# Attention on one core: causal masks added by 64-row products on each head's own rows instead of products with the whole array

## The edit

Both masks are built by products on 64 rows, on the half of the head that they belong to. A 128 x 128 mask has rank too high for 64 rows, so it is added in two halves of 64 columns. For each half there is a selector (`mask_rows`, 64 x 128) that sends each of the 64 contraction rows to the output rows which get that row's pattern, and the pattern (`query_mask` or `key_mask`, 64 rows by 64 columns, repeated for each block). The triangle needs 63 of the contraction rows, and the one left over serves the 64 output rows that are wholly masked in this half (or there is none of these). A diagonal fill gets two products of 4 x 64 = 256 columns in place of one of 512. A group of scores gets four (two halves, two heads in turn) of 64 or 128 columns in place of two of 128 or 256. All constants come in one array by one DMA (0.39 MB in place of two of 0.07 MB each), and ACT makes six bf16 copies at the start in place of three. The order of all other work, the buffers and the waits are as before.

```diff
--- before.py
+++ after.py
@@ -578,8 +578,10 @@
-                    if where == "diagonal":
-                        mm = pe.matmul(bank[:, :], ident16[:, :], causal16[:, :, :].rearrange("p b c -> p (b c)"),
+                    for side in range(2 if where == "diagonal" else 0):
+                        rows = slice(h * ROWS, (h + 1) * ROWS)
+                        mm = pe.matmul(bank[:, :].rearrange("p (b s c) -> p s b c", s=2, c=ROWS)[:, side, :, :],
+                                       mask_rows[rows, 0, side, :], query_mask[rows, side, :, :],
                                        start=False, stop=True, skip_group_check=True)
                     mm.then_inc(s["fill_ready"], 1)
@@ -602,10 +604,12 @@
-                    for h in range(2 if diag else 0):
-                        over = score[:, h, 0:len(pairs) * w].rearrange("p (i w) -> p i w", w=w)[:, :, 0:P]
-                        mm = pe.matmul(over, ident16[:, :], anticausal16[:, 0:len(pairs), :],
-                                       start=False, stop=True, skip_group_check=True)
+                    for side in range(2 if diag else 0):
+                        for h in range(2):
+                            rows = slice(h * ROWS, (h + 1) * ROWS)
+                            over = score[:, h, 0:len(pairs) * w].rearrange("p (i w) -> p i w", w=w)
+                            mm = pe.matmul(over[:, :, side * ROWS:(side + 1) * ROWS], mask_rows[rows, 1, side, :],
+                                           key_mask[rows, side, 0:len(pairs), :], start=False, stop=True, skip_group_check=True)
                     mm.then_inc(s["scores_ready"], 1)
@@ -735,8 +739,11 @@
                 act.copy(ident16[:, :], ident[:, :])
-                act.copy(causal16[:, :, :], causal[:, :].unsqueeze(1).to_broadcast([P, QC // P, P]))
-                act.copy(anticausal16[:, :, :], anticausal[:, :].unsqueeze(1).to_broadcast([P, 2, P]))
+                act.copy(mask_rows[:, :, :, :], masks[:, :, 0:2 * P].rearrange("p k (s m) -> p k s m", s=2))
+                for side in range(2):
+                    cut = slice(2 * P + side * ROWS, 2 * P + (side + 1) * ROWS)
+                    act.copy(query_mask[:, side, :, :], masks[:, 0, cut].unsqueeze(1).to_broadcast([P, QC // P, ROWS]))
+                    act.copy(key_mask[:, side, :, :], masks[:, 1, cut].unsqueeze(1).to_broadcast([P, 2, ROWS]))
@@ -2416,8 +2423,8 @@
-                causal, anticausal = sba("causal", [P, P]), sba("anticausal", [P, P])
-                causal16, anticausal16 = sba("causal16", [P, QC // P, P], BF16), sba("anticausal16", [P, 2, P], BF16)
+                masks, mask_rows = sba("masks", [P, 2, 3 * P]), sba("mask_rows", [P, 2, 2, P], BF16)
+                query_mask, key_mask = sba("query_mask", [P, 2, QC // P, ROWS], BF16), sba("key_mask", [P, 2, 2, ROWS], BF16)
@@ -2434,7 +2441,7 @@
-                        (causal[:, :], d["causal"]), (anticausal[:, :], d["anticausal"]),
+                        (masks[:, :, :], d["masks"].rearrange("p (k c) -> p k c", k=2)),
@@ -2505,6 +2512,11 @@
+    k, m, near = p[:, None] % ROWS, col, col[:, 0:ROWS]
+    below, above, own, last = m == k, m - ROWS == k, near > k, ROWS - 1
+    masks = np.concatenate([
+        below, above & (k < last) | (m < ROWS) & (k == last), NEG * own, NEG * (own | (k == last)),
+        below & (k > 0) | (m >= ROWS) & (k == 0), above, NEG * ((near < k) | (k == 0)), NEG * (near < k)], 1)
```

More of the change, by code:

```diff
@@ L490, in ring_place, with attention_phase @@
     return ring_count(by_scalar, u) + (1 + sum(in_ring(e) and (e[0] == "shift") == by_scalar for e in ev[:n]))
-def attention_phase(nc, ident, causal, anticausal, ident16, causal16, anticausal16, abias, shift0, qparts, kparts, v, qrows16, qt, kt,
+def attention_phase(nc, ident, masks, ident16, mask_rows, query_mask, key_mask, abias, shift0, qparts, kparts, v, qrows16, qt, kt,
                     stack_loaded, attn):
@@ L2445, in two_blocks_program @@
                                 chunks, weights, start_loaded, later)
-                attention_phase(nc, ident, causal, anticausal, ident16, causal16, anticausal16, abias, shift0, qparts, kparts, v, qrows16,
+                attention_phase(nc, ident, masks, ident16, mask_rows, query_mask, key_mask, abias, shift0, qparts, kparts, v, qrows16,
                                 qt, kt, stack_loaded, attn)
@@ L2514, in shape_constants @@
     consts = dict(
-        ident=np.eye(P), causal=np.where(col <= row, 0, NEG), anticausal=np.where(row <= col, 0, NEG),
+        ident=np.eye(P), masks=masks,
         abias=abias, shift0=np.tile(shift0, (P, 1)), krows=np.tile(krows, (2, 1)), qflags=np.tile(qflags, (2, 2)),
```

## The computation

```python
def _L0_attn_ref(hidden_states, W_attn, b_attn, W_proj, b_proj):
    ...
    q, k, v = jnp.split(qkv, 3, axis=-1)             # B, S, E = 2, 1024, 256; H, D = 32, 8
    ...
    scores = jnp.einsum('bhqd,bhkd->bhqk', q, k) / jnp.sqrt(jnp.float32(D))
    rows = jnp.arange(S)[:, None]
    cols = jnp.arange(S)[None, :]
    causal = cols <= rows
    scores = jnp.where(causal, scores, jnp.float32(MASKED_BIAS))
    alibi = jnp.where(causal, (cols - rows).astype(scores.dtype), 0.0)
    scores = scores + alibi * m
    probs = jax.nn.softmax(scores, axis=-1)
    attn = jnp.einsum('bhqk,bhkd->bhqd', probs, v)
```

## The kernel as it stood

| | |
|---|---|
| median of three runs | 1333.31 us |
| span of the profiled execution | 1345.1 us |
| attention (fills, scores, pv) in it | about 66 to 566 us |
| PE busy over the span | 1226.9 us, 91% |
| DVE | 860.2 us, 64% |
| ACT | 572.0 us, 43% |
| POOL | 253.0 us, 19% |
| DVE's block maxima (line 671) | 576 of 686 ns, 367.8 us busy |
| ACT's exponentials (line 648) | 320 of 1029 ns, 318.9 us busy |
| masks of the scores (line 607) | 384 instructions, 62.9 us busy |

### Its profile

How to read it: one execution, slowest core, us unless ns; L and a number is a source line. 1 busy time by engine, 2 the same in 40 slices (tenths; PEclk the granted TensorE clock), 3 DMA queues, 4 the chain that set the end, 5 groups by cost and what they waited for, 6 DMA issues and landing times. The chain is left out here.

```text
span 1345.1 us, 32608 instructions
## 1 busy us (share of the span) xinstructions
PE 1226.9 (91%) x13048; PEld 709.8 (53%) x13080; DVE 860.2 (64%) x1737; ACT 572.0 (43%) x857; POOL 253.0 (19%) x433
## 2 busy tenths in 40 slices
PE   6889999999999999889989977996899999979998
PEld 3523333333333333265656644443788888867775
DVE  7487888887888888057222263898566766664432
ACT  3416767777767777732223204563112111112221
POOL 4400010001000100020466500224311222300000
PEclk9959999999999999999999997998899999999999
DMA  4501211111222110060242230000200000000000
GB/s 128 77 2 17 41 29 27 28 27 27 38 39 32 27 29 4 8 218 0 69 143 87 77 123 0 1 1 0 81 4 4 3 4 4 3 3 0 16 16 32
DMA packets 33836, 49.47 MB, mean 37 GB/s; under 512 B 11995, under 2 KB 22331, under 8 KB 32955
## 3 DMA queue, kind: packets, MB, share of 16 engines
q1 hardware_dynamic: 29211, 36.55, 12.1%
q0 software_dynamic: 3744, 10.23, 2.4%
q10 hardware_dynamic: 768, 1.05, 0.2%
HBM read 23.63 MB, written 9.31 MB: 24 GB/s over the span
## 5 line engine op out<-in xcount | busy, mean ns | idle before, releaser
L671 DVE TENSOR_REDUCE at_block_max<-at_p_ring 128x4 f32<-128x512 f32 x576 | 367.8, 686 | 75.1 <-PE at_p_ring L577 42.6
L648 ACT ACTIVATE at_probs<-at_p_score,abias 128x1024 f32<-128x1024 f32 (+2 forms) x320 | 318.9, 1029 | 125.1 <-PE at_p_score L607 70.6
L577 PE MATMUL at_p_ring<-kt,qt 64*128 64x128 bf16 (+3 forms) x1152 | 187.2, 284 | 15.0 <-DVE at_block_max L671 6.9
L622 PE MATMUL at_p_out<-at_probs,at_vs 128*32 128x512 f32 (+3 forms) x1536 | 165.5, 503 | 0.4 <-ACT at_probs L648 0.4
L601 PE MATMUL at_p_score<-qt,kt 64*128 64x512 bf16 (+3 forms) x768 | 146.5, 332 | 5.7 <-ACT at_probs L648 4.8
L577 PEld LDWEIGHTS at_p_ring<-kt,qt 64*128 64x128 bf16 x1152 | 69.9, 95 | 126.9 <-DVE at_block_max L671 86.6
L714 POOL TENSOR_TENSOR at_shift<-shift,at_row_max 128x16 f32<-128x16 f32 x32 | 7.1, 222 | 422.8 <-DVE at_row_max L677 422.8
L601 PEld LDWEIGHTS at_p_score<-qt,kt 64*128 64x128 bf16 x768 | 38.4, 94 | 86.7 <-ACT at_probs L648 54.4
L2098 ACT COPY rc_ta<-rc_bank 128x256 f32<-128x256 f32 x32 | 10.4, 375 | 149.8 <-PE rc_bank L1852 149.8
L2240 PE MATMUL fi_p_in<-fi_xt,w_in 128*128 128x512 f32 x128 | 62.4, 611 | 0.7 <-ACT fi_xt L2276 0.7
L607 PE MATMUL at_p_score<-anticausal,ident 128*128 128x128 bf16 (+1 forms) x384 | 62.9, 246 | 0.0
(11 more groups left out here) (346 smaller groups left out, 2155.8 us busy)
## 6 DMA issues: line engine op xcount, KB each, us to landing
qt<-qparts SPq DMA_DIRECT2D x96, 64.0 KB, 2.5
kt<-kparts SPq DMA_DIRECT2D x96, 64.0 KB, 2.5
rows<-moe_chosen SPq DMA_DIRECT2D x4, 1024.0 KB, 4.8
w_routed<-in_w_routed_dram SPq DMA_DIRECT2D x1, 2816.0 KB
x<-in_x_dram SPq DMA_DIRECT2D x4, 512.0 KB, 8.9
moe_table<-rows SPq DMA_DIRECT2D x4, 512.0 KB, 2.7
out_dram<-x SPq DMA_DIRECT2D x4, 512.0 KB, 2.9
w_down<-in_w_down_dram SPq DMA_DIRECT2D x1, 1408.0 KB
```

The lines of the kernel that those rows point to most:

```text
L577: mm = pe.matmul(bank[:, col:col + nb * P], qt[nxt][h * ROWS:(h + 1) * ROWS, pair, t * P:(t + 1) * P], kt[nxt][h * ROWS:(h + 1) * ROWS, pa ...
L622: mm = pe.matmul(p_out[32 * h:32 * h + 32, left(k):QC], vs[(now - e[2]) % BUFS][:, key, h, :], probs[g % PROBS][:, h % 2, at:at + w], star ...
L648: act.activation(probs[g % PROBS][:, :, 0:len(pairs) * w], p_score[g % 2][:, :, 0:len(pairs) * w], ACT.Exp, bias=abias[:, c * TPB + key:c ...
L671: dve.tensor_reduce(dst, src, AX.X, ALU.max).then_inc(s["fill_used"], 1)
```

## Measured

Change in run time: -1.6%.

The changed kernel takes 1309.95 us (median of 4 runs, 1306.16 to 1314.02) against 1332.19 us before (median of 4, 1327.91 to 1334.1). The ratio is 0.984, with a 95% interval of 0.981 to 0.987: 22 us faster. The forecast was 1285 us, 48 us faster, with a range up to 1314. The direction and the range held; the gain is less than half of what I forecast.

What follows compares the result with a forecast made beforehand. PE was taken to bound the kernel, busy 28.92 of 29.62 us a unit, with DVE close behind. Gains 41 + 2 + 5 + 1 - 0.5 = 48 us gave 1285 us; eight-in-ten range 1258 to 1314.

Steps and rivals of the forecast that it cites:

- The cost of the masks: In each steady unit, PE's work falls 3.3 us for eight diagonal fills and 3.3 us for twelve groups' score masks.
- the warning about small products: Skill's rule: about 60 cycles overhead per matmul; on 48 score mask products 1.2 us a unit, forecast up to 1288 us.
- The whole bill of 22.3 us a unit: PE's work in a steady unit after the change, forecast to fall from 28.9 us by 6.6.
- The stretches' sum: Steady unit cut into stretches, the busiest engine's time taken in each: sum 26.65, say 26.7 us, against 29.62 before.
- my signs: Expected in the profile after: units about 26.7 us, DVE busy 92%, PE's waits for DVE's reductions the longest.
- the rival "handshake": Score products waiting for ACT's two buffers hold the fills behind them in PE's queue: unit 28.2 us, 1309 us; chance 0.20.
- step 3: Fourteen steady units, about 126 to 541 us: each falls from 29.62 to 26.7 us, 41 us gained together.
- The clock: Rival: PE waits more often, its clock falls to 1.2 GHz for two fifths of the unit: 1365 us; chance 0.05.
- My sign "1.00 from 110 to 540 us": Expected in the profile after: PE's clock granted at 1.00 throughout that stretch.
- steps 4, 5 and 7: Half-clock fills gain 2 us, the unit beginning at half clock gains 5, the kernel's start loses 0.5.
- step 5: The unit that begins at half clock: 3 us gained before 106 us, 2 in the warm rest; 5 together, between 3 and 8.
- step 6: The unit without fills, behind the fourteen: earlier masks shorten ACT's waits, 1 us gained, between 0 and 2.

Runs made afterwards that it cites:

- the control: The kernel before with PE's twelve looped units written out without a branch, the other engines keeping their loops: 1333.61 us, ratio 1.002.
- scores_only: The kernel before with only the score masks as 64-row products, the fills' masks left as they were: 1309.57 us, ratio 0.985.
- before_pad_more: The kernel before with 42 always fulfilled waits more in PE's round, 1798 instructions: 1343.39 us, ratio 1.008.

## Looking back

### Why the prediction was right or wrong

**The bound** was right: PE. The unit did not move when DVE's maxima were halved, and it fell when only products of PE were changed.

**The cost of the masks** was right in its mechanism. The 0.11 us at a change of mode are gone where the masks no longer change it; the halves work side by side; a mask of four products costs its columns (0.11 us for four of 128 columns at 303.93, 0.06 us for four of 64 at 319.58). So the warning about small products that I weighed did not show. A pair of diagonal fills was sized too small, 0.43 us against about 0.57. The whole bill of 22.3 us a unit stands in no view: PE is busy 25.75 us, with waits inside. With DVE's shortened maxima the same products keep it busy for 23.98 us, so the bill is not above that.

**The unit** came out near the forecast, 26.7 us against 27.15, within the 25.9 to 27.7 that I gave, and some of that was luck. The stretches' sum gave DVE 25.8 us in all, where it is busy 24.0; so the waits that the sum left out are worth more than the 0.45 us by which it missed (DVE is idle 3.1 us a unit). Of my signs, DVE is busy 89% of the unit and not 92%, and PE's longest waits are for POOL, ACT and a DMA, with 3.3 us in all for DVE's reductions. The 1309 us of the rival "handshake" were met by luck: it needed units of 28.2 us with PE waiting for ACT. PE does wait for ACT (7.2 us in the third view, 0.5 a unit), but the steady unit is 27.15. Besides the returns only the five units of 27.5 to 28.7 us are longer, about 5 us together; in four of them PE waits over 1 us for the DMA of the shift rows. Why it lands late there is open; the written-out kernel has three such units, up to 28.1 us.

**The fourteen units** (step 3) were the step that failed. 41 us forecast, 16.0 measured from the first to the last of them (414.5 to 398.5 us). With the loop written out, the same distance was 383.0 us, 31.5 less than before (the control has 415.9, with one unit 1.3 us longer than the rest). So 15.5 of the missing 25 us are the three returns and what hangs on them, and 9.5 are the units, mostly 27.2 us in place of 26.7. The sum had no term for the place of the code: I counted every product's time, and added 32 products a unit without asking where their instructions lie. Nothing in the trace of before names the limit, but it shows the loop's returns without a gap and a loop of three units, and the count of instructions could have been made.

**The clock** rival saw that the clock can fall inside the units, but not where. It did fall, to 0.62 and 0.53 in two pieces of 4 us, behind PE's stand-still of 3.45 us at the return; in the steady unit it is 1.00, and in that of the written-out kernel as well. My sign "1.00 from 110 to 540 us" failed at the returns. Of the 5.0 us that the return at 204 us cost, 3.5 are the gap; the rest goes with work at 1.2 GHz (a set of products with the values takes 1.93 us there in place of 1.06).

**The smaller terms** were about right. From the first two shifts, which follow the stretch of fills, to the next one, 3.7 us were gained (22.2 to 18.6) and before them 2.3: 6 against 6.5 forecast for steps 4, 5 and 7 together. Part of it is the clock, granted 0.75 from 92 to 106 us in place of 0.51, which step 5 did not count. The tail (step 6) gave 2.8 against 1. No run takes these steps apart. PE's first fill starts at 66.22 in place of 66.01 us: 0.2 us of setup against 0.5.

### What to carry to other kernels

When an edit adds instructions inside a loop, compare the length of one round with what the engine keeps of its code, beside the time of the added work: here 42 harmless instructions cost 12 us. And when the bounding engine is relieved, the unit can stop short of the next engine's own work: here at 27.2 us, with DVE busy 24.0, and halving DVE's maxima then took off 1.8. A wait that appears in the profile after a change is a candidate and no cause: here one of 0.9 us a unit was removed, another of 0.6 took its place, and the unit fell by 0.1.

### What was not expected of the hardware

- A backward branch on PE costs nothing to see with a round of 1756 instructions. With 1798 or more it costs 1.7 to 3.5 us of gap and 2.0 to 5.2 us in all. The cost goes with the clock: where the clock granted in the 8 us behind the gap stayed at 1.00 (two returns of `scores_only`, the third of `before_pad_more`), the unit is 2.0 to 2.2 us longer; where it was 0.57 to 0.79, the unit is 3.1 to 5.2 us longer. Each such round loads 9 packets of 16 KB on the instruction queue, and a round that stays loads none. At 1786 only the first of three returns was late in the profiled execution.
- Loading code costs nothing to see by itself: the written-out loop loads 21 packets in 255 us and has no gap.
- Products on the two halves of the rows start out of the order of the program. In the earlier trace rows that was seen for plain products. With the masks it goes on, at 319.64 us in the second view: two diagonal fills stand there one after the other, four products and two masks each, and six of the eight products start before the first mask.
- 216 instructions a round of fulfilled waits, spread over the sets of products with the values, cost PE nothing in the units (29.6 us with and without them).
